# An encoder layer and a grouped cross-attention on one core: the bias step, three bias loads, the activation table and 24 transposes in the prologue are put elsewhere

## The chip, the core and the metric

The kernel runs on one core of one Trainium2 chip. The metric is the device time of one execution in microseconds. The chip's engines run side by side and meet at semaphores: TensorE (PE) multiplies and transposes into PSUM, VectorE (DVE) and ScalarE (ACT) work on PSUM and SBUF, GpSimd (POOL) on SBUF, and SyncE (SP) issues most of the transfers. ScalarE issues some transfers too, on a queue of its own.

## What is computed

64 sequences of 64 tokens, width 256, fp32. First an encoder-decoder layer (self-attention `S` and cross-attention `C` of 16 heads, and an MLP), then a grouped cross-attention `G` (32 query heads, 8 key heads) with a closing layer norm.

```python
ln_out = layernorm(hidden_states, ln1_s, ln1_b)
q, k, v = jnp.split(ln_out @ w_qkv + b_qkv, 3, axis=-1)
attn_out = merge_heads(attention(split_heads(q), split_heads(k), split_heads(v), ltor_mask)) @ w_ao + b_ao
x = hidden_states + attn_out
q = layernorm(x, ln2_s, ln2_b) @ w_q + b_q
k, v = jnp.split(encoder_states @ w_kv + b_kv, 2, axis=-1)
x = x + merge_heads(attention(..., cross_mask)) @ w_co + b_co
x = x + gelu(layernorm(x, ln3_s, ln3_b) @ w1 + b1) @ w2 + b2
# second layer
q = x @ Wq + bq;  k = encoder @ Wk + bk;  v = encoder @ Wv + bv
out = softmax(q k / sqrt(8) + mask) v @ Wo + bo
return layernorm(out + x) * gamma + beta
```

## The kernel before

The 4,096 tokens are cut into tiles of 256 (two halves `a` and `b` of 128), which go alternately to two streams, 0 and 1, so there are 8 turns of two tiles. The work of a tile is cut into steps. A step's name is a kind, a stream, and an attention or a number: `LN01a` turns the normalised half `a` of stream 0 (LN 1), `QP`, `KP` and `V` project queries, keys and values, `SC` makes scores, `MX` subtracts the row maximum, `PT` turns the shifted scores (ScalarE takes the exponential as it empties the banks), `PO` multiplies them with the values, `OP` is the output projection, `ET` turns the context tile, `H` and `Y` are the MLP, `ST` and `Z` the statistics and the normalisation, `XB` adds an output bias to the residual.

The order of the steps on each engine is written out by hand in tables of words (PE_ORDERS, DVE_ORDERS, ACT_ORDERS, POOL_ORDERS, SP_ORDERS), each with a first, a repeated and a last part. TensorE writes its results into a ring of four PSUM banks. The banks are dealt out in the order of TensorE's jobs, and a job waits until the reader of the job four places before it (ScalarE, or VectorE for PO, OP, Y, RB and BO) has emptied the bank.

Two steps exist once, in the prologue, and are put into the tables by `build`. `RB` spreads the value biases and the biases of `G` over the partitions by products with ones (L925 to L934); VectorE copies them out (L775 to L781). `BO` multiplies the spread value biases with the three output weights (L944, 12 matmul records) and VectorE adds each product to a row of output bias (L789), which POOL needs before its first XB step. In TensorE's table BO stands ahead of the first PT step; in VectorE's it stands ahead of the first step after RB that is no SC step, which is MX0S00. At the same place VectorE waits for the columns `b_q`, `b_kv` and the weight `Wq`, makes the masked key biases for `C` (L715, L716; `s_ready["C"]`, for which ScalarE waits before KP0C), rearranges `g_q` (L761) and makes the key biases for `G`.

ScalarE begins with 12 small transfers: four columns (b_qkv twice, ln1_s, ln1_b), five rows (L504), three columns (b_q, the first half of b_kv, b1). A column transfer places 256 values (b1: 1,024) one to a partition. Then it waits for POOL's constants, loads the activation table (L521) and takes a first exponential (L522), and only then begins its table with Z01a. TensorE waits for the constants and begins with LN01a, for which it needs Z01a.

Of the kernel before, what the change touches and what calls it, by code (L numbers as in the profile page):

```python
# [10 lines left out]
P = 128  # L11
SEQ = 64
D = 256
# [8 lines left out]
RING = 4  # L22
# [124 lines left out]
def parse(word):  # L147
    half = word[-1] if word[-1] in "ab" else ""
    word = word[:len(word) - len(half)]
    letters = 2 if word[1].isalpha() else 1  # L150
    return (word[:letters], *(int(c) if c.isdigit() else c for c in word[letters:]), *half)


def whole(step):

    return step[:-1] if step[-1] in ("a", "b") else step


def halves(step):

    return {"a": (0,), "b": (1,)}.get(step[-1], (0, 1))


def program(orders, turns, **before):

    first, middle, last = ([parse(word) for word in order.split()] for order in orders)
    steps, count = [], {}
    for step in first + middle * (turns - 3) + last:  # L170
        (tile,) = {count.get((whole(step), t), 0) for t in halves(step)}
        steps.append((step, tile))
        for t in halves(step):
            count[whole(step), t] = tile + 1
    assert set(count.values()) == {turns}
    for kind, once in before.items():
        at = [step[0] for step, tile in steps].index(kind)
        steps.insert(at, ((once, 0), 0))
    return steps
# [25 lines left out]
def ready_jobs(step):  # L205


    if step[0] == "Y":
        return ["out"] if step[2:3] == (3,) else []
    return [job for job, taker in jobs_of(step)]  # L210
# [9 lines left out]

def build(nc, io, out):
    turns = io["x"].shape[0] * SEQ // (NSTREAM * TOK)
    PE = program(PE_ORDERS, turns, SC="RB", PT="BO")
    DVE = program(DVE_ORDERS, turns, SC="RB")
    masks = DVE.index((("RB", 0), 0)) + 1
    DVE.insert(next(n for n in range(masks, len(DVE)) if DVE[n][0][0] != "SC"), (("BO", 0), 0))
    ACTS, POOL, SP = (program(order, turns) for order in (ACT_ORDERS, POOL_ORDERS, SP_ORDERS))
    HALVED = {(whole(step), tile) for steps in (PE, DVE, ACTS, POOL, SP) for step, tile in steps if step != whole(step)}
    JOBS = [(step, tile, job, taker) for step, tile in PE for job, taker in jobs_of(step)]
    BANK = {entry[:3]: n % RING for n, entry in enumerate(JOBS)}  # L230
    SCORES = [(step, tile) for step, tile in PE if step[0] == "SC"]
    FIRST = {"DVE RB": DVE.index(next(e for e in DVE if e[0][0] == "RB")),
             "DVE BO": DVE.index(next(e for e in DVE if e[0][0] == "BO"))}

    with ExitStack() as ctx:
        def sb(name, *free):
            return ctx.enter_context(nc.sbuf_tensor(name, [P, *free], F32))

        def psum(name, *free):
            return ctx.enter_context(nc.psum_tensor(name, [P, *free], F32))  # L240

        def sem(name):
            return ctx.enter_context(nc.semaphore(name))
# [18 lines left out]
        col_q = {a: sb(f"bias_q_{a}", KC) for a in "SCG"}  # L262
        col_k = {a: sb(f"bias_k_{a}", KCHUNKS[a]) for a in "SCG"}
        col_1 = sb("bias_1", HC)
        kmask = {a: sb(f"bias_k_masked_{a}", KCHUNKS[a], JOINT[a]) for a in "SCG"}

        row_kn = sb("row_kn", 64)
        row_vn = sb("row_vn", 64)
        row_k = sb("row_k", 2 * 64)
        row_qn = sb("row_qn", D)  # L270
        row_q = sb("row_q", D)
        row_v = {a: sb(f"row_v_{a}", D) for a in "SCG"}
# [4 lines left out]
        ident = sb("ident", P)  # L277
# [42 lines left out]
        ring = [psum(f"ring{n}", 512) for n in range(RING)]  # L320
# [15 lines left out]
        s_prepool = sem("prologue_pool_chain")  # L336
# [5 lines left out]
        def loaded(name):  # L342
# [5 lines left out]
        filled = [Signal(sem(f"bank_filled{s}"),  # L348
                         [(("Y", s, *step[3:]), tile, "out") if step[0] == "Y" else (step, tile, job) for step, tile in PE
                          if step[1] == s for job in ready_jobs(step)]) for s in both]  # L350
# [3 lines left out]
                  for s in both]  # L354
        by_dve = [Signal(sem(f"bank_emptied_by_dve{s}"),
                         [(step, tile, job) for step, tile in DVE if step[1] == s
                          for job in ({"PO": ["o"], "OP": ["out"], "Y": ["out"], "RB": ["sc", "g"],
                                       "BO": ["sc", "g"]}.get(step[0], []))]) for s in both]
        scored = made("scores_filled", PE, "SC")
        masked = made("scores_masked", DVE, "SC")  # L360
# [44 lines left out]
        def rows(dram):  # L405
            return dram.rearrange("(k p) n -> p k n", p=P)
# [10 lines left out]
        def _(sp):  # L417
# [6 lines left out]
            def load(tile, dram, signal, s, n):  # L424
                sp.dma_start(tile[s][:], dram[n * NSTREAM + s]).then_inc(signal[s].sem, 16)

            def weight(name, tile, dram):
                sp.dma_start(tile, rows(dram)).then_inc(s_load[name], 16)
# [12 lines left out]
            load(ein, e_v, e_loaded, 0, 0)  # L441
            weight("w_ao", w_ao[:], io["w_ao"])
            load(ein, e_v, e_loaded, 1, 0)
            weight("w_co", w_co[:], io["w_co"])
            weight("w_kv", w_kv[:], io["w_kv"])
            for k in range(KC):
# [51 lines left out]
        def _(act):  # L498

            def column(name, tile, src):  # L500
                act.dma_start(tile[:], column_of(src), allow_slow_non_contiguous=True).then_inc(s_load[name], 16)

            def row(name, tile, src):
                act.dma_start(tile[0:1, :], row_of(src)).then_inc(s_load[name], 16)  # L504
# [5 lines left out]
            column("cols_S", col_k["S"], io["b_qkv"][D:2 * D])  # L510
            column("cols_1", col_ln[1][0], io["ln1_s"])
            column("cols_1", col_ln[1][1], io["ln1_b"])
            for tile, src in ((row_v["S"], io["b_qkv"][2 * D:3 * D]), (row_v["C"], io["b_kv"][D:2 * D]),
                              (row_vn, io["bv"]), (row_kn, io["bk"]), (row_qn, io["bq"])):
                row("rows", tile, src)
            column("cols_C", col_q["C"], io["b_q"])
            column("cols_C", col_k["C"], io["b_kv"][0:D])
            column("cols_M", col_1, io["b1"])

            act.wait_ge(s_const, 1)  # L520
            nc.scalar.preload_act_table_set("natural_log_exp_and_others")  # L521
            nc.scalar.activation(first_exp[:], ones1[:, 0:1], ACT.Exp)  # L522

            seen = set()

# [7 lines left out]
            for step, tile in ACTS:  # L533
# [6 lines left out]
                if kind in ("ET", "XT"):  # L540
                    dst = {"ET": eT, "XT": zT}[kind][s]
                    wait(act, filled, s, step, tile, "turn")
                    src = bank(step, tile, "turn")[:].rearrange("p (k n) -> p k n", k=KC)
                    nc.scalar.copy(dst[:, :, cols], src[:, :, cols]).then_inc(by_act[s].sem, 1)  # L544
                elif kind == "Z":
                    n = step[2]
                    src, dst, set_ = (xin if n == 1 else xr)[s], (res if n == 4 else z)[s], int(n > 1)
# [7 lines left out]
                elif kind == "LN":  # L555
                    n = step[2]
                    once(s_load[f"cols_{n}"], 16 * 2)
                    wait(act, filled, s, step, tile, "turn")
                    src = bank(step, tile, "turn")[:].rearrange("p (k n) -> p k n", k=KC)
# [4 lines left out]
                elif kind == "QP":  # L564
# [3 lines left out]
                    src = bank(step, tile, "proj")[:].rearrange("p (k n) -> p k n", k=KC)  # L568
# [4 lines left out]
                elif kind == "KP":  # L573
# [3 lines left out]
                    src = bank(step, tile, "proj")[:].rearrange("p (k n) -> p k n", k=KC)  # L577
# [5 lines left out]
                elif kind == "V":  # L583
                    a = step[2]
                    d, n = HD[a], VPAIRS[a]
# [4 lines left out]
                    src = bank(step, tile, "v")[:, 0:SUB * n * 2 * d].rearrange("p (t g h d) -> p t g h d", t=SUB, h=2, d=d)  # L590
# [114 lines left out]
        def _(dve):  # L705
# [7 lines left out]
            def masked_keys(a):  # L713

                pre(dve.tensor_scalar(col_q[a][:], col_q[a][:], HD[a] ** -0.5, None, ALU.mult))  # L715
                pre(dve.tensor_tensor(kmask[a][:], col_k[a][:, :].unsqueeze(2).to_broadcast([P, KCHUNKS[a], JOINT[a]]),  # L716
                                      headmask[JOINT[a]][:, :].unsqueeze(1).to_broadcast([P, KCHUNKS[a], JOINT[a]]),
                                      ALU.mult))
                dve.sem_inc(s_ready[a], 1)
# [12 lines left out]
            for at, (step, tile) in enumerate(DVE):  # L732
# [4 lines left out]
                if at == FIRST["DVE RB"]:  # L737
# [15 lines left out]
                    pre(dve.tensor_copy(row_q[0:1, :].rearrange("p (j g d) -> p j g d", j=4, d=8),  # L753
                                        row_qn[0:1, :].rearrange("p (g j d) -> p j g d", j=4, d=8)))
                    dve.sem_inc(s_rowed, 1)
                if at == FIRST["DVE BO"]:
                    dve.wait_ge(s_load["cols_C"], 16 * 2)
                    masked_keys("C")
                    dve.wait_ge(s_load["g_q"], 16)
                    for k in range(KC):  # L760
                        pre(dve.tensor_copy(g_q[:, k, :].rearrange("p (j g d) -> p j g d", j=4, d=8),  # L761
                                            g_qn[:, k, :].rearrange("p (g j d) -> p j g d", j=4, d=8)))
                    masked_keys("G")
# [30 lines left out]
                elif kind == "ST":  # L794
                    n = step[2]
                    src, set_ = (xin if n == 1 else xr)[s], int(n > 1)
# [71 lines left out]
        @block.tensor  # L868
        def _(pe):

            pe.wait_ge(s_const, 1)
            seen = set()

# [43 lines left out]

            for step, tile in PE:
                kind, s = step[:2]
# [36 lines left out]
                elif kind in ("QP", "KP", "V"):  # L956
# [9 lines left out]
                    if kind == "QP":  # L966
                        src, made_by = zT[s], {"S": ("LN", s, 1), "C": ("LN", s, 2), "G": ("XT", s)}[a]
                    else:
                        src, made_by = (zT[s], ("LN", s, 1)) if a == "S" else (eT[s], ("ET", s))
# [13 lines left out]
                elif kind == "SC":  # L983
# [5 lines left out]
                    n = SCORES.index((step, tile))  # L989
# [29 lines left out]
                elif kind == "PO":  # L1019
# [8 lines left out]
                    if a == "G":  # L1028
                        turned = su[s][:, first:first + 2, :].rearrange("p k (i x n) -> p k i x n", i=4, x=2)
                        for k in range(2):  # L1030
                            for q in range(BPS):
                                for x in range(2):
                                    for i in range(4):
                                        at, lo = VAT[a][2 * (i % 2) + x], k * P + q * SEQ
# [9 lines left out]
                    else:  # L1044
                        turned = su[s][:, first, :].rearrange("p (i k n) -> p k i n", k=KC, i=4)
                        for k in range(KC):
                            for q in range(BPS):
                                for i in range(4):
                                    at, lo = VAT[a][4 * k + i], k * P + q * SEQ
# [61 lines left out]
```

## Time and profile before

| | |
|---|---|
| median of 3 runs | 965.57 us (961.17 to 968.25) |
| profiled execution | 965.31 us |
| its span | 963.6 us |
| TensorE busy | 912.6 us (95%) |
| VectorE busy | 686.8 us (71%) |
| ScalarE busy | 637.9 us (66%) |
| POOL busy | 229.8 us (24%) |

The busy share of an engine is the time its instructions took over the span. The timeline merges neighbouring instructions of one kind into a row with its start and its length; the bracket at the end of a row says how long the engine stood idle before it and what released it.

### The profile page before, as it was taken

How to read it: one execution, taken by the hardware profiler on the slowest of the kernel's cores; microseconds unless marked ns; L12 is line 12 of the kernel's file. 1: busy time of each engine (PE TensorE's matmuls, PEld its weight loads, DVE VectorE, ACT ScalarE, POOL GpSimd, SP SyncE). 2: the span in 40 equal slices, each digit the busy share in tenths (PEclk: the TensorE clock that was granted, in tenths of full speed). 3: DMA queues.
4: the chain of work that ended last, by engine and by line, in shares of the span. 5: the costliest groups of instructions: out<-in, count | busy, mean ns of one | idle time of the engine just before them, and what ended most of it. 6: DMA issues, size and time to landing. Idle time of an engine off the chain costs nothing.

```text
span 963.6 us, 28446 instructions
## 1 busy us (share of the span) xinstructions
PE 912.6 (95%) x12238; PEld 753.5 (78%) x12238; DVE 686.8 (71%) x911; ACT 637.9 (66%) x1442; POOL 229.8 (24%) x443
## 2 busy tenths in 40 slices
PE   5899999999999999999999999999999999999995
PEld 5677777888878888788788887788887877888773
DVE  5582975969487793968849596695949689396945
ACT  4585874757757666657758586575875587688553
POOL 2221022130502205121131213213050140504222
PEclk9999999999999999999999999999999999999998
DMA  9200000100001000100001000010000000000000
GB/s 245 83 27 1 2 16 4 40 13 5 24 4 40 15 3 23 34 11 15 3 26 40 13 4 2 26 39 14 5 24 26 7 24 9 1 2 13 17 1 23
DMA packets 30758, 22.26 MB, mean 23 GB/s; under 512 B 14503, under 2 KB 29866, under 8 KB 30634
## 3 DMA queue, kind: packets, MB, share of 16 engines
q1 hardware_dynamic: 27952, 20.43, 7.4%
q8 instruction: 98, 1.61, 0.7%
q10 hardware_dynamic: 2682, 0.01, 0.2%
q14 instruction: 26, 0.21, 0.1%
HBM read 16.24 MB, written 4.19 MB: 21 GB/s over the span
## 4 chain that ended last, share of the span: by engine, by line
PE 84%; DVE 6%; ACT 6%; issue 2%; POOL 1%; ACTq 1%; DMA 0%; POOLq 0%; DVEq 0%
PE ring L914 27%; PE ring L1081 12%; PE ring L1016 9%; PE ring L1064 8%; PE ring L980 7%; PE scores L1005 6%; PE ring L905 4%; PE ring L1050 3%; PE ring L1035 3%; PE ring L1041 3%; PE ring L1054 3%; DVE mx L838 1%; DVE su L839 1%; DVE su L818 1%; ACT vb0S L593 1%
## 5 line engine op out<-in xcount | busy, mean ns | idle before, releaser
L688 POOL TENSOR_SCALAR negm<-mv 128x2 f32<-128x2 f32 (+1 forms) x78 | 15.0, 193 | 635.4 <-DVE mv L805 633.3
L839 DVE TENSOR_TENSOR su<-su,mx 128x1024 f32<-128x1024 f32 x128 | 156.9, 1225 | 4.4
L838 DVE TENSOR_REDUCE mx<-su 128x16 f32<-128x1024 f32 x128 | 155.2, 1213 | 1.3 <-DVE bias_o_G L789 0.2
L600 ACT ACTIVATE su<-ring 128x512 f32<-128x512 f32 x256 | 136.5, 604 | 26.1 <-PE ring L1016 25.3
L1016 PE MATMUL ring<-ident,su 128*128 128x128 f32 x1024 | 133.1, 276 | 9.6 <-DVE su L839 8.4
L1016 PEld LDWEIGHTS ring<-ident,su 128*128 128x128 f32 x1024 | 115.5, 142 | 26.6 <-DVE su L839 13.0
L914 PE MATMUL ring<-zT,w 128*128 128x256 f32 (+1 forms) x576 | 116.8, 357 | 1.0 <-ACT zT L561 1.0
L1081 PE MATMUL ring<-w,su 128*128 128x256 f32 x512 | 117.7, 382 | 0.0
L914 PEld LDWEIGHTS ring<-zT,w 128*128 128x128 f32 x576 | 99.9, 190 | 14.6 <-issue 2.5
L1081 PEld LDWEIGHTS ring<-w,su 128*128 128x128 f32 x512 | 95.1, 190 | 15.8 <-issue 3.1
L818 DVE TENSOR_TENSOR su<-scores,mask_g 128x1024 f32<-128x1024 f32 x64 | 75.1, 1213 | 34.1 <-PE scores L1005 34.0
L818 DVE TENSOR_TENSOR su<-scores,mask_c 128x1024 f32<-128x1024 f32 x32 | 39.1, 1221 | 68.1 <-PE scores L1005 68.1
L846 DVE TENSOR_TENSOR cT<-ring,rec 128x256 f32<-128x256 f32 x96 | 39.6, 421 | 54.6 <-ACT rec L611 54.2
L608 ACT ACTIVATE rec<-ring 128x256 f32<-128x256 f32 x96 | 36.9, 384 | 58.8 <-PE ring L1041 39.5
L914 PE MATMUL ring<-zT,w_qkv 128*128 128x256 f32 (+1 forms) x320 | 66.2, 354 | 2.4 <-ACT vb0S L593 1.3
L619 ACT ACTIVATE su<-ring,bias 128x256 f32<-128x256 f32 (+1 forms) x144 | 55.0, 449 | 14.6 <-PE ring L914 14.2
L544 ACT COPY zT<-ring 128x512 f32<-128x512 f32 (+1 forms) x18 | 9.7, 538 | 80.8 <-PE ring L905 80.8
L561 ACT ACTIVATE zT<-ring,ln_b,ln_s 128x256 f32<-128x256 f32 (+1 forms) x120 | 55.8, 521 | 10.3 <-PE ring L905 10.0
L914 PEld LDWEIGHTS ring<-zT,w_qkv 128*128 128x128 f32 x320 | 52.5, 201 | 12.2 <-issue 5.1
L857 DVE TENSOR_TENSOR xr<-ring,xb 128x512 f32<-128x512 f32 (+1 forms) x58 | 34.4, 596 | 33.5 <-PE ring L1064 31.4
L552 ACT ACTIVATE z<-xr,shift,rstd 128x256 f32<-128x256 f32 x64 | 35.8, 596 | 27.8 <-POOL shift L691 27.8
L690 POOL TENSOR_TENSOR rstd<-veps,neghalf 128x2 f32<-128x2 f32 (+1 forms) x78 | 50.3, 645 | 6.5
(153 smaller groups left out, 1687.9 us busy)
## 6 DMA issues: line engine op xcount, KB each, us to landing
xin<-in_x SPq DMA_DIRECT2D x16, 256.0 KB, 3.4
ein<-in_ctx SPq DMA_DIRECT2D x16, 256.0 KB, 3.3
out<-res SPq DMA_DIRECT2D x14, 256.0 KB, 2.4
w<-in_L_xattn_w SPq DMA_DIRECT2D x2, 1024.0 KB, 6.8
mask_c<-in_mask_Bx1xSxS_ff SPq DMA_DIRECT2D x16, 64.0 KB, 2.1
mask_g<-in_mask_Bx1xSxS_ff SPq DMA_DIRECT2D x16, 64.0 KB, 1.9
w_qkv<-in_L_xattn_w_qkv SPq DMA_DIRECT2D x1, 768.0 KB, 5.8
w_kv<-in_L_xattn_w_kv SPq DMA_DIRECT2D x1, 512.0 KB, 7.6
```

Of the source, the lines that this page charges most:

```text
L561: last = nc.scalar.activation(zT[s][:, k, cols], src[:, k, cols], ACT.Identity, bias=col_ln[n][1][:, k:k + 1], scale=col_ln[n][0][:, k:k + 1])
L600: nc.scalar.activation(su[s][:, SLOT[step[2:]], n * 512:(n + 1) * 512], bank(step, tile, f"p{n}")[:], ACT.Exp).then_inc(by_act[s].sem, 1)
L619: last = nc.scalar.activation(su[s][:, m // 2, lo + cols.start:lo + cols.stop], bank(step, tile, "h")[:, k * TOK + cols.start:k * TOK + co ...
L818: dve.tensor_tensor(su[s][:, SLOT[a, t, k], :].rearrange("p (i h k) -> p i h k", i=4, k=SEQ), scores[:, :, lo:lo + 256].rearrange("p i (h ...
L838: link(dve.tensor_reduce(top, v, AX.X, ALU.max))
L839: dve.tensor_tensor(v, v, top.unsqueeze(2).to_broadcast([P, 16, SEQ]), ALU.subtract).then_inc(shifted[s].sem, 1)
L914: last = nc.tensor.matmul(b[:, m * TOK + cols.start:m * TOK + cols.stop], w[:, k, (m0 + m) * P:(m0 + m + 1) * P], src[:, k, cols], start=( ...
L980: last = nc.tensor.matmul(o[:, t * width:(t + 1) * width], src[:, k, t * P:(t + 1) * P], w[:, k, :], start=(k == 0), stop=(k == KC - 1))
L1005: last = nc.tensor.matmul(dst.rearrange("p (j k) -> p j k", k=SEQ), qT[s][a][r, c, tok:tok + SEQ], kbd[s][a][r, block_of:block_of + g, tok ...
L1016: last = nc.tensor.transpose(b[:, c * P:(c + 1) * P], su[s][:, SLOT[step[2:]], lo:lo + P], ident[:])
L1064: last = nc.tensor.matmul(b[:, t * D:(t + 1) * D], cT[s][:, k, t * P:(t + 1) * P], w_of[a][3][:, k, :], start=(k == 0), stop=(k == KC - 1))
L1081: last = nc.tensor.matmul(b[:, t * D:(t + 1) * D], su[s][:, c // 4, lo:lo + P], w_2[:, c, :], start=(c == 0 and t == halves(step)[0]), sto ...
```

## The change

TensorE does BO ahead of the first PO step instead of ahead of the first PT step. VectorE does BO ahead of its first PO step; the key biases of `C` come right behind the first MX step, and `g_q` with the key biases of `G` right behind the second. The three columns b_q, b_kv, b1 are issued by SP, between the second context tile and w_co. ScalarE loads its table and takes the first exponential ahead of the five row transfers. TensorE turns the identity 24 times into the ring's last bank as soon as POOL has made it, ahead of its wait for the constants.

```diff
-    PE = program(PE_ORDERS, turns, SC="RB", PT="BO")
+    PE = program(PE_ORDERS, turns, SC="RB", PO="BO")
     DVE = program(DVE_ORDERS, turns, SC="RB")
-    masks = DVE.index((("RB", 0), 0)) + 1
-    DVE.insert(next(n for n in range(masks, len(DVE)) if DVE[n][0][0] != "SC"), (("BO", 0), 0))
+    DVE.insert(next(n for n in range(len(DVE)) if DVE[n][0][0] == "PO"), (("BO", 0), 0))
...
-             "DVE BO": DVE.index(next(e for e in DVE if e[0][0] == "BO"))}
+             "DVE C": [n for n in range(len(DVE)) if DVE[n][0][0] == "MX"][0] + 1,
+             "DVE G": [n for n in range(len(DVE)) if DVE[n][0][0] == "MX"][1] + 1}
...
             load(ein, e_v, e_loaded, 1, 0)
+            column("cols_C", col_q["C"], io["b_q"])
+            column("cols_C", col_k["C"], io["b_kv"][0:D])
+            column("cols_M", col_1, io["b1"])
             weight("w_co", w_co[:], io["w_co"])
...
             column("cols_1", col_ln[1][1], io["ln1_b"])
+
+            act.wait_ge(s_const, 1)
+            nc.scalar.preload_act_table_set("natural_log_exp_and_others")
+            nc.scalar.activation(first_exp[:], ones1[:, 0:1], ACT.Exp)
             for tile, src in ((row_v["S"], io["b_qkv"][2 * D:3 * D]), (row_v["C"], io["b_kv"][D:2 * D]),
                               (row_vn, io["bv"]), (row_kn, io["bk"]), (row_qn, io["bq"])):
                 row("rows", tile, src)
-            column("cols_C", col_q["C"], io["b_q"])
-            column("cols_C", col_k["C"], io["b_kv"][0:D])
-            column("cols_M", col_1, io["b1"])
-
-            act.wait_ge(s_const, 1)
-            nc.scalar.preload_act_table_set("natural_log_exp_and_others")
-            nc.scalar.activation(first_exp[:], ones1[:, 0:1], ACT.Exp)
...
-                if at == FIRST["DVE BO"]:
+                if at == FIRST["DVE C"]:
                     dve.wait_ge(s_load["cols_C"], 16 * 2)
                     masked_keys("C")
+                if at == FIRST["DVE G"]:
                     dve.wait_ge(s_load["g_q"], 16)
...
         def _(pe):
 
+
+            pe.wait_ge(s_prepool, 2)
+            for n in range(24):
+                nc.tensor.transpose(ring[RING - 1][:, 0:P], ident[:], ident[:])
             pe.wait_ge(s_const, 1)
```

TensorE's order in the first turn, before, from the first keys of `C` (KP0C) on; `ring` is the bank ring, `scores` the score banks, `su` the shifted scores, `vspread` the spread value biases:

```order
L914 MATMUL ring<-eT,w_kv 128x256 x4
L1005 MATMUL scores<-kbd0S,qT0S 64x128 x16
L944 MATMUL ring<-w_ao,vspread_S 128x256 x2
L944 MATMUL ring<-w_co,vspread_C 128x256 x2
L944 MATMUL ring<-g_o,vspread_G 128x256 x2
L1016 MATMUL ring<-ident,su 128x128 x8
L914 MATMUL ring<-eT,w_kv 128x256 x4
L1050 MATMUL ring<-su,vb0S 32x64 x16
```

The same place with the change (its lines stand 5 further down):

```order
L919 MATMUL ring<-eT,w_kv 128x256 x4
L1010 MATMUL scores<-kbd0S,qT0S 64x128 x16
L1021 MATMUL ring<-ident,su 128x128 x8
L919 MATMUL ring<-eT,w_kv 128x256 x4
L949 MATMUL ring<-w_ao,vspread_S 128x256 x2
L949 MATMUL ring<-w_co,vspread_C 128x256 x2
L949 MATMUL ring<-g_o,vspread_G 128x256 x2
L1055 MATMUL ring<-su,vb0S 32x64 x16
```

The three bias products moved behind PT0S00 and KP1C and stand directly ahead of PO0S0. VectorE before, from the offset of the first scores to the maximum of the first half:

```order
L831 TENSOR_TENSOR su<-su,off_s 128x1024
L715 TENSOR_SCALAR bias_q_C<-bias_q_C 128x2
L716 TENSOR_TENSOR bias_k_masked_C<-bias_k_C,headmask 128x4
L761 COPY g_q<-su 128x256 x2
L715 TENSOR_SCALAR bias_q_G<-bias_q_G 128x2
L716 TENSOR_TENSOR bias_k_masked_G<-bias_k_G,headmask 128x4
L789 TENSOR_TENSOR bias_o_S<-bias_o_S,ring 128x256
L789 TENSOR_TENSOR bias_o_C<-bias_o_C,ring 128x256
L789 TENSOR_TENSOR bias_o_G<-bias_o_G,ring 128x256
L838 TENSOR_REDUCE mx<-su 128x16
L839 TENSOR_TENSOR su<-su,mx 128x1024
```

With the change, from the same offset on:

```order
L832 TENSOR_TENSOR su<-su,off_s 128x1024
L839 TENSOR_REDUCE mx<-su 128x16
L840 TENSOR_TENSOR su<-su,mx 128x1024
L715 TENSOR_SCALAR bias_q_C<-bias_q_C 128x2
L716 TENSOR_TENSOR bias_k_masked_C<-bias_k_C,headmask 128x4
L803 BN_STATS stats<-xin 128x6
L806 BN_AGGR mv<-stats 128x2
L819 TENSOR_TENSOR su<-scores,mask_s 128x1024
```

The maximum follows the offset directly; the key biases of `C` stand behind it, and the others come after the second half's maximum.

## Rows read from the trace of the kernel before

**Rows 1.** Busy time, share of the span and instructions of each engine (page, part 1)
```profile
PE 912.6 (95%) x12238; PEld 753.5 (78%) x12238; DVE 686.8 (71%) x911; ACT 637.9 (66%) x1442; POOL 229.8 (24%) x443
```

**Rows 2.** Timeline 0 to 45 us, start, length, engine, line: the start
```profile
2.88 1.12 ACTq L504 DMA_DIRECT2D row_v_S<-in_L_xattn_b_qkv  x1
...
3.21 0.22 POOL L644 TENSOR_SCALAR_AFFINE_SELECT onehot<-onehot 128x16 f32<-128x16 f32 x1
...
5.34 0.46 ACTq L501 DMA_DIRECT2D bias_q_C<-in_L_xattn_b_q  x1
...
6.00 0.50 SPq L428 DMA_DIRECT2D w_kv<-in_L_xattn_w_kv  x1
...
6.59 0.19 POOL L691 TENSOR_TENSOR shift<-negm,rstd 128x1 f32<-128x1 f32 x1
6.87 1.28 ACT L521 ACT_TABLE_LOAD   x1 [6.87 <-issue]
...
8.27 0.58 ACT L552 ACTIVATE z<-xin,shift,rstd 128x256 f32<-128x256 f32 x1
...
9.00 0.66 PE L905 MATMUL ring<-ident,z 128*128 128x128 f32 x2 [9.00 <-ACT z L552]
...
9.76 0.81 ACT L561 ACTIVATE zT<-ring,ln_b,ln_s 128x128 f32<-128x128 f32 x2 [0.91 <-PE ring L905]
```

**Rows 3.** Transfers issued in 0 to 45 us: size, median us to landing
```profile
w_kv<-in_L_xattn_w_kv SPq DMA_DIRECT2D x1, 512.0 KB, 7.6
...
ln_b<-in_L_xattn_ln_b ACTq DMA_DIRECT2D x1, 1.0 KB, 6.5
...
bias<-in_L_xattn_b ACTq DMA_DIRECT2D x1, 4.0 KB, 10.2
```

**Rows 4.** The same timeline, first projections to the bias rows
```profile
12.98 4.51 PE L914 MATMUL ring<-zT,w_qkv 128*128 128x128 f32 x24
...
15.37 0.28 DVE L753 COPY row_q<-row_qn 1x256 f32<-1x256 f32 x1
...
17.42 0.71 PE L925 MATMUL ring<-ones,row_v_S 1*128 1x128 f32 x4
```

**Rows 5.** The same timeline, from the first offset scores to the first output product
```profile
21.23 2.92 PE L980 MATMUL ring<-w_qkv,zT 128*128 128x256 f32 x8
...
21.82 1.23 DVE L831 TENSOR_TENSOR su<-su,off_s 128x1024 f32<-128x1024 f32 x1
...
23.47 0.62 DVE L761 COPY g_q<-su 128x256 f32<-128x256 f32 x2
...
24.64 1.89 PE L914 MATMUL ring<-eT,w_kv 128*128 128x256 f32 x8
...
26.46 0.69 PE L1005 MATMUL scores<-kbd0S,qT0S 32*64 32x128 f32 x32
26.63 1.93 ACT L580 ACTIVATE kbd0C<-ring,bias_k_masked_C,headmask 128x256 f32<-128x256 f32 x4
...
27.08 1.13 PE L944 MATMUL ring<-w_ao,vspread_S 128*128 128x256 f32 x4
...
31.54 1.22 DVE L838 TENSOR_REDUCE mx<-su 128x16 f32<-128x1024 f32 x1 [0.24 <-DVE bias_o_G L789]
...
34.07 1.97 PE L1016 MATMUL ring<-ident,su 128*128 128x128 f32 x8 [4.13 <-DVE su L839]
...
38.21 0.65 PE L1050 MATMUL ring<-su,vb0S 128*32 128x64 f32 x32
...
41.01 0.42 DVE L846 TENSOR_TENSOR cT<-ring,rec 128x256 f32<-128x256 f32 x1 [1.54 <-ACT rec L611]
41.06 1.04 PE L1016 MATMUL ring<-ident,su 128*128 128x128 f32 x8
```

**Rows 6.** The same timeline: TensorE's KP1Sa
```profile
42.96 1.13 PE L914 MATMUL ring<-zT,w_qkv 128*128 128x128 f32 x8
```

**Rows 7.** Windows of one us, TensorE: busy time (matmuls), granted clock, DMA share, GB/s
```profile
34.00:35.00 1.00, 0.93 (x5) 0.50 0.00 0
```

## The prediction

> **What bounds the kernel now.** I read the busy totals first: TensorE is busy for 95% of the span [rows 1], so outside its few holes every microsecond is TensorE's. The order of work on each engine is fixed by tables, and nothing in the diff touches a turn after the first, so what the change can do is start the steady part sooner or later. I therefore read the timeline of the first 45 us, and asked of TensorE where it stands still and what ended the pause. There are two places. It does nothing until 9.00 us, when ScalarE has normalised the first half tile [rows 2], and it does nothing from about 29.9 to 34.07, where the row says 4.13 us idle, ended by VectorE's `su` at L839 [rows 5]. At the second place VectorE was not working on something long. It had the offset scores ready at 21.82+1.23 = 23.05, then turned to the bias preparations (the `g_q` row at 23.47), waited for the bias products that TensorE makes from 27.08, added them, and began the row maximum only at 31.54 [rows 5]. So a finished score tile waits 8.5 us behind bias work that nobody needs yet.
>
> **The bias step moves (the large term).** With `BO` off VectorE's path, the maximum follows the offset at 23.05, and the two operations that took from 31.54 to 34.07, 2.5 us with their waits [rows 5], end by about 25.6. That is before TensorE has done its second scores (26.46+0.69 = 27.15, next start 27.08). Now TensorE's order is PT0S00, KP1C, BO, PO0S0, and I take rows at the full clock: PT0S00, 8 transposes, 1.04; KP1C, 8 matmul records of 128x256, from start to next start 26.46-24.64 = 1.82 [rows 5]. BO is 12 such records, so 2.7. From 27.1 these give 28.1, 29.9 and 32.6 as the ends, so PO0S0 starts at 32.6 and not at 38.21 [rows 5]: a gain of **5.6 us**. About 4.1 of it is the hole; the rest is that PT0S00 and KP1C ran at half clock after the hole. The granted clock was 0.50 in the microsecond from 34 [rows 7], and 8 transposes took 1.97 there against 1.04 at 41.06 [rows 5].
>
> What is late next? The banks of the ring: PT0S00 now takes the ones that V0Sa and ET1 leave (ScalarE is done with them ahead of its `kbd0C` row at 26.63 [rows 5]); KP1C takes LN11a's, free at the same time; BO's first takes KP0C's, which ScalarE leaves at 26.63+1.93 = 28.56, before the 29.9 at which it is asked for. VectorE: the C keys (two operations, about 0.4 together) end near 26.0, and ScalarE's `kbd0C`, which waits for them, starts at 26.63, so 0.6 us of cover. The second scores are there at 27.3; four operations of 1.23 take VectorE to 32.3, the G keys (two copies, 0.62 at 23.47, and two small operations; 1.2 with their waits, my estimate) to 33.5, and three adds, each estimated at the 0.42 of `cT` and a wait, to 35.2. The product `cT`, at 41.01 before [rows 5], comes at 35.2, 5.8 earlier. TensorE asks for it in OP0Sa, behind PO0S0, V1C and PT0S10. Those took 41.06-38.21 = 2.85 and 1.04, so it asks at 32.6+3.9 = 36.5, and the bias adds keep about 0.9 us of cover (0.42 of the 1.3 goes to `cT` itself); without that cover each late microsecond costs one. POOL can bias x from the first add on, at 34.1, and its taker on VectorE is the residual behind OP0Sa, past 37: three microseconds for one addition. Bounds of this term: if TensorE is at half clock from 27 on, PT0S00 costs 1.97 and KP1C and BO about 0.9 more, and the term is 3.7. If the V0S projections, whose 8 records took 2.92 at 21.23 against 1.89 for as many at 24.64 [rows 5], come out at the full clock, it gains 1.0 more: 6.6.
>
> **The start (the small term).** ScalarE issues four columns, five rows and three columns, and only then loads its table at 6.87, 1.28 us long; `z` starts at 8.27 although POOL's shift was ready at 6.59+0.19 = 6.78 [rows 2]. Now the table follows the four columns and the wait for the constants (POOL's last one ends at 3.21+0.22 = 3.43): 3.5 to 4.8, the first Exp to 5.05. The five rows took from 2.88 to 5.34 = 2.46 [rows 2]; put behind, they end at 7.5 and `z` starts there, 0.8 earlier. Below that stands the next wait: LN01a on ScalarE needs `ln_b`. That is the issue just ahead of 2.88, a column of 0.5 us (three take 6.87-5.34 = 1.5 [rows 2]), and it lands 6.5 us after it [rows 3], at 8.9, against 9.76 for LN01a now. So QP0Sa starts 0.8 earlier. Behind it follow 24 records of 128x128, 4.51 us or 0.19 each [rows 4], against 1.13/8 = 0.14 at full clock [rows 6]: 1.1 us if all of them get it. TensorE then reaches the bias rows RB sooner than 17.42, but not before VectorE has made them: 15.37+0.28 = 15.65 [rows 4]. So this term ends at 1.77, whatever the clock. ScalarE's order puts the first `z` of stream 1, whose statistics do not come earlier, ahead of its QP0Sa and can hold a part back, so I set the low end at 0.5. I take **1.3**: 0.8 from the table and half of what is left from the clock.
>
> The 24 transposes: two cost 0.66 cold [rows 2] and a further one 0.22 (eight in 1.97 [rows 5]), so 0.66+22x0.22 = 5.5 us, from 1.6 to 7.1, ahead of the first real ones at about 8.0. Their cost is nothing while 0.9 us of cover stands; they have only the identity to wait for. The Trainium skill, TensorE: Matmul & The Clock Gate, Part 1, says that "the default state is throttled, and activity releases the throttle". By it the start would give the full 1.8 if the clock stays up over the pause from 7.1 to 8.0, and the sum would be 7.4; no row here shows a pause of that kind.
>
> **The three columns on SP's queue.** Their issue costs ScalarE 6.87-5.34 = 1.5 us [rows 2] and SP now the same. Everything behind them on SP's queue is issued 1.5 later: w_co, w_kv, g_o, g_q, the three bias rows, g_k, g_v, w_q, the masks, w_1, w_2. The first wanted is w_kv: issued at 6.00 [rows 2], landed 7.6 later [rows 3] at 13.6, taken at 24.64 [rows 5], which leaves 11 us. The columns go in 4-byte pieces, and the 4 KB one took 10.2 us to land [rows 3], so w_kv might be at 7.5+10.2 = 17.7: hidden. The five rows land by 7.5+6.5 = 14.0 if they take what `ln_b` took; VectorE has three short copies to make of them that now end at 15.65 [rows 4], so they are wanted at about 14.8. Cost: 0, with 0.8 of cover.
>
> The Trainium skill's page DMA: Bandwidth & Descriptors (Rules for kernel authors) says that a non-contiguous last dimension becomes one descriptor per element; the 10.2 us agree that this is slow. It is the slower rival below, and does not enter the sum.
>
> **Sum.** 5.6+1.3 = 6.9. The profiled execution took 965.3 us (span 963.6 and 1.7 around it), practically the median of the runs, 965.6. 965.3-6.9 = **958.4 us**, 0.7% less.
>
> **Rivals.**
> 1. *Both terms hold and stay* (0.68): 958.4, from 956.9 (1.8+6.6) to 961.1 (0.5+3.7). For it: the tables are static and TensorE's later pauses are waits for engines that are shifted as well.
> 2. *The gain shrinks* (0.19): TensorE falls to half clock again somewhere in the first 60 us, or VectorE's chain of scores, offset and maximum takes back what TensorE won, because the bias adds now stand directly ahead of `cT`. With the 0.9 us of cover used up and 2 more lost: 965.3-3.9 = 961.4, up to 964. Against it: VectorE's own gain at `cT` is 5.8.
> 3. *More than forecast* (0.10): the clock is up from the first real transposes through V0S, 8.4 us, and the end falls better too: 955.5 or less. Against it: RB cannot go before 15.65.
> 4. *Slower* (0.03): the 1,536 four-byte pieces jam SP's queue so that w_kv comes late and KP0C, and all behind it on TensorE, waits. It decides when w_kv lands after 24.64+6.9 = 31.5 or so; at 40 us the kernel takes 965.3+8.5 = 974. Against it: 13.6 now, and a worst landing of 10.2 us.
>
> **Chances.** A measurement of this kernel can tell about 1% (9.7 us) from no change; the three runs of before lie 7 us apart, and I widen by that: two thirds of it, half a spread each way, on 956.9 to 961.4 gives 953.5 to 964. Faster by over 1% means below 955.9: case 3 and the lower tail of case 1, 0.12. Slower by over 1%: 0.02, from case 4. The rest, 0.86, is within 1%.
>
> **What would show it.** The hole before the first transposes of `su` (L1016, there L1021) is gone, and that row starts near 26 in place of 34.07; the `kbd0C` row doesn't start after the C keys; the first PO0S0 row stands near 31.3 (32.6 less 1.3); `cT` near 34. ScalarE's table row stands at 3.5, `z` at 7.5, zT at 8.9, RB's row at 16.1. The granted clock shows no 0.50 at 34 us. Wrong, if VectorE waits on DMA for rows or columns, if the first real transposes wait for the 24, if a new pause of TensorE stands before OP0Sa, or if the shift at the start of the second turn is less than at 38 us.

## The result and the profile after

The changed kernel takes 950.58 us (950.22 to 951.72, 4 runs) against 965.44 (961.17 to 968.25): a ratio of 0.9852, 95% interval 0.9814 to 0.9889. That is 14.9 us less, where 7 were forecast. The profiled execution's span is 950.0 us against 963.6, so the two traces hold 13.6 us of it.

The busy totals of the page, to be read beside [rows 1]:

```profile
PE 913.4 (96%) x12262; PEld 756.1 (80%) x12262; DVE 685.8 (72%) x911; ACT 637.8 (67%) x1442; POOL 227.8 (24%) x443
```

Nothing became cheaper: TensorE is busy 0.8 us longer, for 24 more matmuls and 24 more weight loads. All of the gain is idle time of TensorE that is gone. The start first, from the timeline of the changed kernel (start, length, engine, line; idle time before it and what ended it):

```profile
1.57 4.82 PE L875 MATMUL ring<-ident 128*128 128x128 f32 x24 [1.57 <-POOL ident L634]
...
3.50 1.28 ACT L518 ACT_TABLE_LOAD   x1 [3.50 <-POOLq L646]
...
3.51 0.49 ACTq L507 DMA_DIRECT2D row_v_S<-in_L_xattn_b_qkv  x1
...
6.67 0.60 ACT L552 ACTIVATE z<-xin,shift,rstd 128x256 f32<-128x256 f32 x1 [1.68 <-POOL shift L691]
...
7.42 0.41 PE L910 MATMUL ring<-ident,z 128*128 128x128 f32 x2 [1.03 <-ACT z L552]
...
8.83 0.81 ACT L561 ACTIVATE zT<-ring,ln_b,ln_s 128x128 f32<-128x128 f32 x2 [1.55 <-DMA ln_b<-in_L_xattn_ln_b]
...
9.78 2.05 PE L919 MATMUL ring<-zT,w_qkv 128*128 128x128 f32 x8 [1.95 <-ACT zT L561]
...
16.66 0.71 PE L930 MATMUL ring<-ones,row_v_S 1*128 1x128 f32 x4
```

Beside [rows 2] and [rows 4]: `z` starts 1.6 us earlier, but ScalarE then stands for `ln_b` and its `zT` gains 0.93; the bias rows (L930) come at 16.66 and not at 17.42, 0.76 earlier. The stretch of the bias step, beside [rows 5]:

```profile
22.18 1.22 DVE L839 TENSOR_REDUCE mx<-su 128x16 f32<-128x1024 f32 x1
...
25.88 1.93 ACT L580 ACTIVATE kbd0C<-ring,bias_k_masked_C,headmask 128x256 f32<-128x256 f32 x4
...
26.33 1.09 PE L1021 MATMUL ring<-ident,su 128*128 128x128 f32 x8
...
28.99 1.03 PE L949 MATMUL ring<-w_ao,vspread_S 128*128 128x256 f32 x4
...
31.67 0.65 PE L1055 MATMUL ring<-su,vb0S 128*32 128x64 f32 x32
...
34.71 0.43 DVE L847 TENSOR_TENSOR cT<-ring,rec 128x256 f32<-128x256 f32 x1 [0.24 <-DVE bias_o_G L790]
...
35.39 1.03 PE L1069 MATMUL ring<-w_ao,cT 128*128 128x256 f32 x4
```

The row maximum starts behind the offset, the transposes of `su` at 26.33 with no hole before them, and PO0S0 at 31.67 against 38.21: 6.54 us earlier, close to the forecast 6.9. So in this pair of traces the prologue did what was predicted, and 7 us must come from behind it. Taking each matmul's start in the trace of before less its start in this one, the lead stays at 6.5 to 6.7 us up to 237 us, and then rises in four places, at 237 to 242, 352 to 356, 466 to 470 and 580 to 584 us of the kernel before, to 13.7. These are turns that the diff does not touch. The first of the places, TensorE in the timeline of the kernel before (PO0G, PO1C twice, PO0G):

```profile
235.59 1.05 PE L1041 MATMUL ring<-su,ones_G 128*32 128x256 f32 x16
...
237.95 0.22 PE L1050 MATMUL ring<-su,vb1C 128*32 128x64 f32 x1 [0.88 <-issue]
...
239.29 1.08 PE L1035 MATMUL ring<-su,vb0G 128*32 128x64 f32 x63
...
241.84 0.62 PE L1041 MATMUL ring<-su,ones_G 128*32 128x256 f32 x2 [0.61 <-issue]
...
242.39 1.09 PE L1016 MATMUL ring<-ident,su 128*128 128x128 f32 x8
```

and the same matmuls in the changed kernel:

```profile
228.90 1.05 PE L1046 MATMUL ring<-su,ones_G 128*32 128x256 f32 x16
...
229.76 0.63 PE L1055 MATMUL ring<-su,vb1C 128*32 128x64 f32 x32
...
231.52 1.33 PE L1040 MATMUL ring<-su,vb0G 128*32 128x64 f32 x63
...
233.69 1.09 PE L1021 MATMUL ring<-ident,su 128*128 128x128 f32 x8
```

From the first row to the last it is 6.80 us before and 4.79 after: 2.0 us in this turn. TensorE paused twice in the middle of a group of short matmuls, once between two matmuls of one accumulation step, and "issue" says that no semaphore ended the pause. The waits of TensorE from 190 to 720 us, before, then after (engine, line, released by: us in all, times, longest):

```profile
PE ring L1050 <- issue: 2.9, 4, 0.9
PE ring L1041 <- issue: 2.3, 4, 0.7
```

```profile
PE ring L1040 <- issue: 0.2, 1, 0.2
```

What TensorE waits for there is suggested by the DMA columns of one-microsecond windows, since no other transfer runs in that stretch. Before (busy time, matmuls, granted clock, DMA share, GB/s):

```profile
235.00:236.00 1.00, 1.00 (x64) 1.00 0.09 16
...
237.00:238.00 1.00, 0.12 (x10) 1.00 0.00 0
...
239.00:240.00 1.00, 1.00 (x64) 1.00 0.08 16
...
241.00:242.00 1.00, 0.39 (x5) 1.00 0.00 0
```

Each pause falls in the second microsecond after one 16 KB transfer. The page names the queue, with packets and megabytes:

```profile
q8 instruction: 98, 1.61, 0.7%
```

I take this for TensorE's own program. 98 packets and 1.61 MB make 16.4 KB each, and the trace holds 24,476 matmuls and weight loads of TensorE and 596 waits, 25,072 instructions or 255.8 for each of the 98. So a piece of code is 256 instructions. In the changed kernel the pieces of the same stretch are fetched earlier with respect to the work:

```profile
225.00:226.00 1.00, 1.00 (x11) 1.00 0.07 16
...
230.00:231.00 1.00, 1.00 (x64) 1.00 0.07 16
```

The first comes while TensorE still turns score tiles, 24 matmuls of 128x128 (11 in that microsecond), and not in the run of short ones (64 in a microsecond, and as many weight loads). The second still falls in the short ones, but with more of the old piece left. From the start of a transfer to the first instruction of its piece, the traces hold these counts of matmuls and weight loads, at the two boundaries of each of the four turns: 111 to 153 before, all eight with a pause, and 202 to 253 with the change, all eight without one. At the eight pauses the work went on 2.2 to 2.7 us after the transfer had begun.

The theory to test: **the 24 transposes put 48 instructions ahead of the program, which moves the place where each piece of code ends, so that more instructions are left when the fetch of the next piece begins; the run of short matmuls, which eats 256 instructions in about 3 us, then no longer reaches the end first.**

### The profile page after: what moved, and what is told of

Read it like the earlier page. It is cut to its first block, busy times and chain, and to the rows that moved or that the text cites. A ratio compares the mean times of both kernels' runs of the same rounds, so it can differ in the third digit from the quotient of the medians.

```text
span 950.0 us, 28494 instructions
## 1 busy us (share of the span) xinstructions
PE 913.4 (96%) x12262; PEld 756.1 (80%) x12262; DVE 685.8 (72%) x911; ACT 637.8 (67%) x1442; POOL 227.8 (24%) x443
## 3 DMA queue, kind: packets, MB, share of 16 engines
q8 instruction: 98, 1.61, 0.7%
## 4 chain that ended last, share of the span: by engine, by line
PE 83%; DVE 8%; ACT 4%; issue 2%; POOL 1%; DMA 1%; ACTq 0%; POOLq 0%; DVEq 0%
PE ring L919 28%; PE ring L1086 12%; PE ring L1021 9%; PE ring L1069 8%; PE ring L985 6%; PE scores L1010 6%; PE ring L910 4%; PE ring L1055 3%; PE ring L1040 3%; PE ring L1059 2%; PE ring L1046 2%; DVE mx L839 2%; DVE su L840 2%; DVE su L819 2%; DVE su L832 1%
```

## The experiments

Each time is a median, its ratio that to the kernel before measured beside it on the same chip.

### Without the transposes, and the transposes alone

```diff
-            pe.wait_ge(s_prepool, 2)
-            for n in range(24):
-                nc.tensor.transpose(ring[RING - 1][:, 0:P], ident[:], ident[:])
```

> The changed kernel without its 24 transposes; all else as in the change. Theory A (code fetch): the 24 transposes put 48 instructions (a weight load and a matmul each) ahead of TensorE's program, so every later 16 KB piece of its code (256 instructions of 64 bytes) begins at another place of each turn; the pauses that the kernel before has in the runs of short matmuls at 237, 241, 351, 355, 465, 469, 579 and 583 us are TensorE waiting for such a piece. Without the transposes they return: about 950.6+7 = 957.5 us, TensorE's first PO step still near 31.7, and pauses of 0.4 to 0.9 us at L1050 and L1041's rows again. Theory B (the pauses vanished because the other edits start the steady part 6.5 us earlier and it meets other phases of something): 951 us, no pauses. Theory C (the transposes' clock warm-up is worth what is missing): a loss inside the first 20 us.

957.4 us, ratio 0.9914 (0.9885 to 0.9942), where theory A had 957.5 and theory B 951. The pauses are back, TensorE's waits from 190 to 720 us:

```profile
PE ring L1052 <- issue: 3.2, 4, 1.0
PE ring L1043 <- issue: 2.6, 4, 0.9
```

One of the turns in the timeline of this run:

```profile
457.51 0.32 PE L1052 MATMUL ring<-su,vb1C 128*32 128x64 f32 x8 [0.97 <-issue]
457.62 0.64 PE L1056 MATMUL ring<-su,ones_S 128*32 128x256 f32 x8
458.05 0.66 PE L1052 MATMUL ring<-su,vb1C 128*32 128x64 f32 x32
458.50 0.64 PE L1056 MATMUL ring<-su,ones_S 128*32 128x256 f32 x8
458.93 1.10 PE L1037 MATMUL ring<-su,vb0G 128*32 128x64 f32 x64
459.82 0.64 PE L1043 MATMUL ring<-su,ones_G 128*32 128x256 f32 x8
461.40 0.64 PE L1043 MATMUL ring<-su,ones_G 128*32 128x256 f32 x8 [0.94 <-issue]
```

From the first pause to the second stand 8+8+32+8+64+8 = 128 matmuls, each with its weight load: 256 instructions, one piece. This holds for every trace kept. Counting TensorE's matmuls, weight loads and waits from the start of its program, the 16 traces have 60 pauses of 0.2 us or more that no semaphore ended, and all 60 stand at 193 or 194 past a multiple of 256: at one and the same place of the piece, whatever was put ahead and whichever matmul stands there.

The start is no worse without the transposes; it was better in the profiled execution, where the bias rows came at 15.70, when VectorE had made them (`DVEq`), and not at 16.66:

```profile
15.70 0.71 PE L927 MATMUL ring<-ones,row_v_S 1*128 1x128 f32 x4 [0.16 <-DVEq L755]
```

The same three lines added to the kernel before, nothing else:

> The kernel before with only the 24 transposes added. Theory A: the prologue gains next to nothing (the first PO step stays within 0.5 us of 38.2), yet the pauses at 237 to 583 us are gone: 965.4-7 = 958.4 us. Theory B: no change, 965 us. Theory C: a gain inside the first 20 us only, at most 1.8 us.

957.07 us, ratio 0.9924 (0.9893 to 0.9954), with the hole of the bias step in its place but none of the eight pauses (one of 0.3 us stands at 573 us):

```profile
30.96 1.97 PE L1019 MATMUL ring<-ident,su 128*128 128x128 f32 x8 [4.12 <-DVE su L839]
```

My expectation that its prologue would gain nothing did not hold in the trace: that row stood at 34.07 before. I put the 3.1 us down to the clock: this execution had it at the full level from 13.3 to 30.3 us, the profiled one of before at 0.50 from 19.9 to 23.3 (the last section has more). It was the fastest of the five, 2.6 us below their median, so its prologue is not the usual one. The steady part added 7.7 us to the lead. Theory B, that an earlier steady part meets another phase, falls with these two runs.

### The count of instructions or their work

```diff
-                nc.tensor.transpose(ring[RING - 1][:, 0:P], ident[:], ident[:])
+                nc.tensor.transpose(ring[RING - 1][0:32, 0:32], ident[0:32, 0:32], ident[0:32, 0:32])
```

> The changed kernel with its 24 transposes cut to 32x32: the same count of instructions, a small part of their array time. Theory A: 950.6 us like the change, no pauses at 230 to 590 us, since only the count of instructions matters; the start may lose a few tenths. Theory C (clock): about 957, the 7 us gone.

950.24 us, ratio 0.9844 (0.9821 to 0.9868): the whole gain, with transposes that take 1.46 us in place of 4.82 and leave the first real ones at 0.66 us, so neither the clock at the start nor the array's work makes it. The run without transposes, on the same chip beside it, took 7.2 us more.

```profile
1.58 1.46 PE L875 MATMUL ring<-ident 32*32 32x32 f32 x24 [1.58 <-POOL ident L634]
```

With 128 of these small ones (`range(128)`), that is 256 instructions, one whole piece:

> The changed kernel with 128 transposes of 32x32 in place of the 24: 256 instructions ahead of the program, exactly one 16 KB piece, so the later pieces begin again where they begin without any. Theory A: the pauses of the kernel before return at the same matmuls, about 957.5 us, and 1 us more if the 128 delay the first real transposes (958.5). Theory B or C: 951 to 952 us, no pauses.

959.45 us, ratio 0.9937 (0.9914 to 0.996), above the 957.5 to 958.5 expected. The waits from 190 to 720 us, and the row of the same pause as 457.51 above:

```profile
PE ring L1055 <- issue: 4.7, 5, 1.3
PE ring L1046 <- issue: 2.3, 3, 0.9
```

```profile
459.24 0.32 PE L1055 MATMUL ring<-su,vb1C 128*32 128x64 f32 x8 [0.97 <-issue]
```

A whole piece of code ahead puts every boundary back where it was; this trace holds 99 of the 16 KB transfers and not 98. Six of the eight pauses of the run without transposes stand at the same matmuls here; the second ones of the first two turns were not there in this execution, and the turn at 688 us had two more. The 128 transposes end at 8.58 us and the bias rows come at 16.96, later than the 15.70 without them, which can account for the 2 us above 957.4. This is the run that tells code fetch from other uses of the transposes: more of the same instructions take the gain away again.

### The two planned terms by themselves

The bias step's move alone (the edits of `PE`, `DVE`, `FIRST` and the `if at ==` lines of the diff):

> The kernel before with the bias step's move alone (BO and the key biases at their new places; loads, table and TensorE's start as before). The prediction's large term alone: 5.6 us, 959.7 us; the first PO step at about 32.6, no pause of 4 us ahead of the first transposes of su. The instruction count is that of before, so by the code-fetch theory the pauses in the runs of short matmuls from 237 us on stay. A theory in which the early start of the steady part removes them gives 952.

958.67 us against 964.19, ratio 0.9931 (0.991 to 0.9953): 5.5 us (4.5 to 8.7 by the interval), where 5.6 was forecast, and the pauses are there, 4.5 and 1.8 us at the two lines. The profiled execution had PO0S0 at 29.58 and not at the expected 32.6; it had the full clock from 13.7 us on.

The table load and the three columns alone:

> The kernel before with the table load ahead of the rows and the three columns on SP's queue, nothing else. The prediction's small term without its transposes: 0.8 us, 964.5 us; ScalarE's first LN at 8.85 and not at 9.76, the bias rows RB 0.7 to 0.8 earlier. No wait for a transfer that was not there.

963.73 us, ratio 0.9995 (0.9971 to 1.0018): between 2.8 us gained and 1.7 lost, so neither the expected 0.8 nor nothing is ruled out. The trace has the step, `zT` at 8.69 behind 1.49 us of waiting for `ln_b`, and the bias rows at 15.42, held by VectorE. The expectation that no new wait for a transfer would appear missed this one.

### Other counts

40 full transposes (`range(40)` in the changed kernel):

> The changed kernel with 40 full transposes of the identity in place of 24. They end near 8.2, before ScalarE can go on at 8.83, so they cost nothing, and they leave a shorter pause before the first projections, so that the clock may stay at its full level through 9.8 to 16.5: up to 1.4 us gained. 80 instructions ahead of the program in place of 48 move the pieces of code further into the sparse part: by the code-fetch theory no pauses return. 949 to 950.6 us. If the pieces now end inside the short matmuls, pauses return and it is 953 to 957.

953.08 us, ratio 0.9882 (0.9839 to 0.9925). That is 2.5 us above the change's 950.58, but the intervals of the two ratios overlap. The clock did stay up: the first eight projection matmuls took 1.13 us where the change's took 2.05, and the bias rows came at 15.55, held by VectorE.

```profile
9.97 1.13 PE L919 MATMUL ring<-zT,w_qkv 128*128 128x128 f32 x8 [1.05 <-ACT zT L561]
...
13.34 2.05 PE L919 MATMUL ring<-zT,w_qkv 128*128 128x128 f32 x16 [1.13 <-ACT zT L561]
15.55 0.71 PE L930 MATMUL ring<-ones,row_v_S 1*128 1x128 f32 x4 [0.16 <-DVEq L755]
```

But 1.13 us of it went into a new wait for ScalarE, and new pauses without a releaser stand elsewhere, two of over 0.5 us, one of them from 110.8:

```profile
111.35 0.84 PE L1046 MATMUL ring<-su,ones_G 128*32 128x256 f32 x10 [0.53 <-issue]
```

8, 16, 32 and 64 small transposes:

> The changed kernel with 8 transposes of 32x32 in place of 24 full ones: 16 instructions ahead of the program. By the code-fetch theory a third of the way: the pauses at the first short matmuls shrink but don't vanish, 952 to 957 us. If the pauses hang on anything but the place of the code, 950.5.

> The changed kernel with 16 transposes of 32x32 at the start, 32 instructions. Between 8 of them (951.7 us, two turns with pauses) and 24 (950.2, none): 950.2 to 951.5 us, at most one turn with a pause at L1055 or L1046.

> 32 transposes of 32x32, 64 instructions. 40 full ones gave 953.1 us with pauses near the grouped scores at 111 and 724 us. By the code-fetch theory the count decides, not the size: 950 to 953 us, and if pauses come back they stand at matmuls near those.

> 64 transposes of 32x32, 128 instructions, half a piece of code. By the code-fetch theory the pieces begin half a piece away from those of the kernel without transposes: the pauses at L1055 and L1046 of that kernel are not there, or stand at other matmuls of the same run; 951 to 956 us, in any case below the 959.5 of 128 transposes.

| small transposes | instructions ahead | us (lowest to highest) | ratio (95%) |
|---|---|---|---|
| 0 | 0 | 957.4 (955.64 to 958.34) | 0.9914 (0.9885 to 0.9942) |
| 8 | 16 | 951.68 (950.64 to 952.88) | 0.9867 (0.9824 to 0.991) |
| 16 | 32 | 950.04 (948.91 to 951.97) | 0.9842 (0.981 to 0.9874) |
| 24 | 48 | 950.24 (948.73 to 951.33) | 0.9844 (0.9821 to 0.9868) |
| 32 | 64 | 951.53 (949.24 to 953.11) | 0.9861 (0.9823 to 0.9899) |
| 64 | 128 | 949.13 (948.29 to 950.61) | 0.9832 (0.9801 to 0.9863) |
| 128 | 256 | 959.45 (956.46 to 961.35) | 0.9937 (0.9914 to 0.996) |

A few instructions are enough, and most counts are good; it is the kernel before, at zero, that stands in the bad spot. The rows were measured on three chips, so the ratios are to be compared; by their intervals none of 8 to 64 is told from the change. 8 gave more than the third that I expected, though three pauses, 3.1 us in all, were left in its trace, and 64 came 2 us below the 951 to 956 expected.

### The same instructions elsewhere in the program

The changed kernel without its transposes at the start; 24 small ones stand ahead of XT0 of one tile of stream 0, in the bank that XT0 then overwrites:

```diff
-            def turn_rows(step, src, b):
+            def turn_rows(step, src, b, pad=0):
                 s = step[1]
+                for n in range(pad):
+                    nc.tensor.transpose(b[0:32, 0:32], ident[0:32, 0:32], ident[0:32, 0:32])
...
-                    turn_rows(step, xr[s], claim(step, tile, "turn", known))
+                    turn_rows(step, xr[s], claim(step, tile, "turn", known), 24 if (s, tile) == (0, 3) else 0)
```

> The changed kernel without its 24 transposes at the start; 24 transposes of 32x32 (48 instructions) stand instead in the middle of TensorE's program, ahead of XT0 of the fourth tile of stream 0, at about 422 us. By the code-fetch theory the pauses ahead of that place (near 228, 342 and 346 us) stay as without the transposes, and those behind it (near 456, 460, 571 and 575) vanish: half of the 7 us, about 954 us. If what counts is anything that the transposes do at the start (clock, a delay), it is 957.4.

952.26 us (951.14 to 956.45), ratio 0.9871 (0.9834 to 0.9908), better than the expected 954. In the profiled execution the two pauses of the turn at 229 and 233 us were there and the two at 342 to 346, also ahead of the transposes, were not, which is more than the place explains; behind them only one of 0.2 us stood.

```profile
PE ring L1054 <- issue: 0.9, 1, 0.9
PE ring L1045 <- issue: 0.3, 1, 0.3
PE ring L1039 <- issue: 0.2, 1, 0.2
```

This left open whether the place decides alone, so the transposes went to tile 6 (behind every pause) and to tile 1 (ahead of every pause), side by side:

> As e9_mid, with the 24 small transposes ahead of XT0 of the seventh tile of stream 0, near 760 us, behind every pause of the kernel before. By the code-fetch theory nothing is gained: 957.4 us as without the transposes, pauses near 228, 342, 456 and 571 us stay. If the count of instructions in the whole program mattered in another way: 950.

> The same with the transposes ahead of XT0 of the second tile of stream 0, near 193 us, ahead of every pause and far from the prologue. By the code-fetch theory all of the gain: 950.2 us, no pauses at L1054 or L1045. If the transposes work by what they do at the start: 957.4.

959.23 us, ratio 0.9937 (0.9914 to 0.996), with the transposes late; 952.15 us, ratio 0.986 (0.9834 to 0.9886), with them early. The two programs hold the same instructions and do the same work, and differ by 7.1 us. The late one keeps its pauses,

```profile
PE ring L1054 <- issue: 3.1, 4, 1.0
PE ring L1045 <- issue: 1.4, 2, 0.7
```

and the early one has none in its waits of that stretch. Both are 2 us above what I expected; the start of both profiled executions was about 2 us later than in that without transposes (half clock at 18 to 22 us).

## Why the prediction was wrong

The time, 950.6, lies below the range of 953.5 to 964; the gain was 14.9 us where 6.9 was forecast. A gain of over 1% had been given a chance of 0.12. By its steps:

- **The bias step, 5.6 us: right.** Between the bias rows and PO0S0 the trace gains 6.54-0.76 = 5.8, and the move alone measures 5.5. The order of events was that predicted: `kbd0C` at 25.88 did not wait for the C keys, `cT` at 34.71 was done at 35.14, ahead of OP0Sa at 35.39 (0.25 us of cover where 0.9 was worked out), no new pause of TensorE.
- **The start, 1.3 us: its size is not settled.** It is 0.76 in the pair of traces, 1.7 and 2.0 at the bias rows in the traces without transposes and of the start alone, which had the full clock from 13 us on, and nothing that a measurement tells by itself. The wait for `ln_b` came as named, and `zT` gained 0.9 of the 1.6 us that `z` won. I had worked out that the rows' issue costs ScalarE time after the table, and it did not: they were issued from 3.51 on beside the table load, and `z` stood at 6.67 and not at 7.5, waiting for POOL.
- **The 24 transposes: their cost right, their worth wrong.** They end at 6.39, 1 us ahead of the first real ones. The first real transposes took 0.41 us and not 0.66, so the clock was up. The rule of the Trainium skill (TensorE: Matmul & The Clock Gate, Part 1), that activity releases the throttle, agrees. The clock did not stay up: the granted clock was 0.54 in the microsecond from 9 and 0.50 in the next, and the eight projections took 2.05 us. With 40 of them it was up there, and the bias rows came at 15.55, about the 15.65 that I had named as the bound.
- **The columns on SP's queue: right**, nobody waits for them, nor for the five rows.
- **The step that failed** is in the first paragraph: "nothing in the diff touches a turn after the first, so what the change can do is start the steady part sooner or later". The order of the steps is untouched, but each instruction put ahead moves all later code against its fetch. I had cost the 24 transposes by the array time alone, "they have only the identity to wait for", and put their effect on every later turn at nothing. Missing from the sum are about 7 us: 957.4 less 950.24, without them and with 24 small ones, and 7.1 by the early and late pair. 6.9+7 would have given 951.5.

The rows that would have told were in the trace of before: eight waits of TensorE for "issue" of 0.4 to 0.9 us, 5.2 us in all, inside accumulation groups and repeated each turn. I had read the pauses of the first 45 us only, on the ground that the change acts there. The rival "more than forecast" had the right side and the wrong mechanism, the clock; that 950.6 lies in its "955.5 or less" is luck. The condition of "the gain shrinks", half clock again, did come (19.3 to 22.7 us), but the trace of before had as much (19.9 to 23.3). The sum of that rival takes 0.9 us of used-up cover for lost time; by its own terms it is 960.4 and not 961.4. The range is widened by 3.4 us below and 2.6 above, which neither half of the 7 us nor half of two thirds of it gives; no even widening by these would have reached 950.6.

The Trainium skill, Runtime: NRT & Kernel Launch, Instruction fetch mechanics, says that an engine's code comes in blocks of 16 KiB, 256 instructions, by the sequencer's own queue, and that the cost of crossing a boundary is "mostly hidden". The trace agrees on the blocks (98 packets of 16.4 KB, 255.8 instructions each) and on "mostly": of 98 fetches eight show a pause of over 0.2 us. Those eight cost 7 us.

What stays open: why the fetch of a given piece starts when it does. At the same matmuls a pause came in most executions and not in all (with the transposes in the middle, at 229 us but not at 342), and 24 full or small, 16 and 64 transposes are alike while 40 brought pauses at other places. That the pauses stand at the ends of the pieces is shown; a rule that tells ahead at which of these ends the fetch comes late is not.

## What to carry to other kernels

In the trace of a long unrolled kernel, look for pauses that no semaphore ends, inside runs of very short matmuls (here 64 in a microsecond, each with its weight load), and repeated each turn; set them against the instruction queue. If they are there, a few filler instructions ahead of the run can remove them, and any edit that changes the count of instructions, even in the prologue, can bring them or take them away: so compare an edit's effect with the same edit at another count before it is given a reason. A step that only blocks others, as the bias adds did here, is worth moving even in a prologue: 5.5 us.

## What the hardware showed that I had not expected

- TensorE's code fetch: 256 instructions in about 3 us of short matmuls can outrun the fetch of the next 16 KB; at the 60 pauses of 0.2 us or more the work went on 2.2 to 2.9 us after the transfer had begun. They were up to 1.3 us each, and the whole effect 7 us in 950. Part of it is not in the idle column: at 237 to 242 us the idle times add up to 1.49 us and the stretch is 2.0 longer; where the other 0.5 went is not shown.
- The clock in the first 40 us differs from execution to execution. Before, it was granted at the half level twice after its first rise, from 19.9 and from 33.5 us; with the change from 9.1 and from 19.3; without the transposes it rose at 13.3 and stayed. The lead at 56 us, behind the bias step, was 6.5 us in the profiled execution of the change and 8.8 to 9.0 in those without transposes and with 24 small ones, kernels with the same other edits there. A gain under 2 us in the prologue can't be read from one trace.
